# Attention with a quantised feed-forward layer on one core: the last batch in units of half the rows, new tables, and two operations moved to VectorE

**Trace summary.** The page is one execution under the profiler, slowest core; times in us unless marked ns, Lnnn a source line. Parts: engine busy times, 40 slices in busy tenths (PEclk is TensorE's granted clock), DMA queues, the critical chain, the costliest instruction groups (busy, mean ns, idle before and its releaser), DMA issues.

```text
span 729.0 us, 15146 instructions
## 1 busy us (share of the span) xinstructions
PE 553.2 (76%) x5863; PEld 255.3 (35%) x5863; DVE 520.6 (71%) x887; ACT 408.9 (56%) x598; POOL 373.3 (51%) x505
## 2 busy tenths in 40 slices
PE   4275998588798886898789887978888888782633
PEld 2132342233234333444334334334334343331413
DVE  0379888488788876688787867587899775268682
ACT  2310777377576755466576765665667658562320
POOL 4520023000647855555767856364688585623352
PEclk9655999799999997899999999899999999895555
DMA  3394006602210093020130282010300000000000
GB/s 105 74 244 117 2 3 144 162 2 53 74 39 2 17 213 79 1 53 17 37 90 2 52 204 52 2 54 16 82 17 1 4 1 3 15 16 0 0 15 14
DMA packets 34220, 37.88 MB, mean 52 GB/s; under 512 B 6390, under 2 KB 19766, under 8 KB 34150
## 3 DMA queue, kind: packets, MB, share of 16 engines
q1 hardware_dynamic: 33238, 36.39, 20.3%
q10 hardware_dynamic: 912, 0.54, 0.3%
HBM read 19.64 MB, written 16.78 MB: 50 GB/s over the span
## 4 chain that ended last, share of the span: by engine, by line
PE 31%; DVE 26%; POOL 22%; issue 12%; ACT 5%; DMA 3%; SPq 1%; POOLq 0%; DVEq 0%; ACTq 0%
DVE top L865 15%; PE yt_ps L580 8%; PE ring L544 4%; PE ring L561 4%; PE misc L519 3%; POOL hc L1225 2%; POOL hx L1233 2%; POOL hx L1231 2%; PE misc L490 2%; ACT probs L740 2%; POOL hx L1235 2%; PE misc L475 2%; PE ring L531 1%; POOL eg L1289 1%; PE misc L504 1%
## 5 line engine op out<-in xcount | busy, mean ns | idle before, releaser
L865 DVE TENSOR_REDUCE top<-ring 128x2 f32<-128x1024 f32 (+3 forms) x384 | 350.6, 950 | 96.2 <-PE ring L531 61.0
L740 ACT ACTIVATE probs<-ring 128x1024 f32<-128x1024 f32 x288 | 292.2, 1026 | 116.8 <-PE ring L531 75.4
L580 PE MATMUL yt_ps<-probs,v_op 128*32 128x512 f32 (+3 forms) x1536 | 166.4, 522 | 0.6 <-ACT probs L740 0.6
L561 PE MATMUL ring<-q_op,k_op 59*128 59x512 bf16 (+3 forms) x768 | 121.8, 340 | 47.2 <-DVE top L865 30.7
L544 PE MATMUL ring<-k_op,q_op 56*128 56x512 f16 (+3 forms) x768 | 127.2, 354 | 33.8 <-DMA k_op<-scratch_k 17.9
L544 PEld LDWEIGHTS ring<-k_op,q_op 56*128 56x128 bf16 x768 | 38.2, 96 | 150.9 <-issue 92.1
L1284 POOL TENSOR_TENSOR r<-r,yq 128x128 f32<-128x128 f32 x32 | 16.1, 504 | 125.5 <-DVE yq L904 125.5
L561 PEld LDWEIGHTS ring<-q_op,k_op 59*128 59x128 f16 x768 | 37.4, 94 | 113.0 <-issue 57.1
L531 PE MATMUL ring<-ident,mask_s 64*128 64x64 bf16 x1024 | 59.2, 197 | 0.0
L531 PEld LDWEIGHTS ring<-ident,mask_s 64*128 64x128 bf16 x1024 | 47.5, 101 | 16.6 <-issue 4.7
L531 PEld LDWEIGHTS ring<-ident,mask_t 64*128 64x128 bf16 x1024 | 45.8, 98 | 17.1 <-issue 3.3
(11 more groups left out here) (187 smaller groups left out, 780.6 us busy)
## 6 DMA issues: line engine op xcount, KB each, us to landing
q_op<-scratch_q SPq DMA_DIRECT2D x32, 224.0 KB
k_op<-scratch_k SPq DMA_DIRECT2D x32, 224.0 KB
scratch_k<-k_part SPq DMA_DIRECT2D x32, 192.0 KB, 3.2
scratch_q<-q_part SPq DMA_DIRECT2D x32, 128.0 KB, 3.1
scratch_q<-q_part SPq DMA_DIRECT2D x16, 192.0 KB, 3.3
xp<-in_L_attn_x_dram SPq DMA_DIRECT2D x4, 512.0 KB, 4.9
r<-in_L_attn_x_dram SPq DMA_DIRECT2D x8, 256.0 KB, 2.9
out_dram<-z SPq DMA_DIRECT2D x8, 256.0 KB, 2.3
```

The source lines that it names most:

```text
L561: last = nc.tensor.matmul(ring[slot][:, e, at:at + n], k_op[lo:lo + rows, pair, j * P:(j + 1) * P], q_op[lo:lo + rows, pair, (c + 1) * CHU ...
L580: last = nc.tensor.matmul(yt_ps[32 * q:32 * (q + 1), lo:CHUNK], v_op[:, j, 4 * a + q, :], probs[:, (STEPS * a + tile) % P_RING, q % 2, at: ...
L740: nc.scalar.activation(probs[:, n % P_RING, :, :], ring[(2 * n + 1) % 3][:, :, :], ACT.Exp, scale=SCALE).then_inc(t_exp.sem, 1)
L865: last = nc.vector.tensor_reduce(top[:, kc, :, p, i], ring[slot][:, :, at:at + n], AX.X, ALU.max)
```

**Timings so far.**

- time, median of 2 runs: 728.18 us (725.61 to 730.75)
- profiled execution: its own time, its span: 730.79 us, 729.0 us
- TensorE busy: 553.2 us (76%)
- VectorE busy: 520.6 us (71%)
- ScalarE busy: 408.9 us (56%)
- GpSimd busy: 373.3 us (51%)
- chain that ended last: TensorE 31%, VectorE 26%, GpSimd 22%, issue 12%
- mean granted TensorE clock: 0.877

**Task.**

```python
k_eff = (W_dq.T @ W_uq.T @ W_uk).reshape(nh, hs, n_kvl)
v_eff = transpose((W_uv.T @ W_o.T).reshape(n_kvl, nh, hs), (1, 0, 2))
c_kv = x @ W_dkv.T
q_lat = einsum('bqhd,hdl->bhql', (x @ W_dq.T @ W_uq.T).reshape(B, T, nh, hs), k_eff)
attn = softmax(where(causal, einsum('bhql,bkl->bhqk', q_lat, c_kv) / sqrt(hs), -inf))
y = einsum('bhql,hld->bqhd', einsum('bhqk,bkl->bhql', attn, c_kv), v_eff)
x = layernorm(x + y)

def fp4_quant_dequant(x):                       # blocks of 16 along the last dim
    scale = maximum(max(abs(xb)) / 6.0, 1e-12)
    return GRID[searchsorted(MID, abs(xb / scale))] * sign(xb) * scale

def fp4_linear(x, w):
    return einsum('bsk,nk->bsn', fp4_quant_dequant(x), fp4_quant_dequant(w))

h = silu(fp4_linear(x, w_gate)) * fp4_linear(x, w_up)
out = layernorm(x + fp4_linear(h, w_down))
```

**Patch.**

- The last batch is worked in seven units in place of four quads: quad 0 whole, then chunk 0 of quads 1 and 2, chunk 1 of quad 1, chunk 0 of quad 3, chunk 1 of quads 2 and 3. Each unit has its own split, transpose and transfer of the row maxima. The maximum tiles are put in another order so that those of chunk 0 come first.
- The tables of steps are set anew, for the usual batches and for the last one. Steps of the last batch's tables count from its own first step; 72 and up lie behind attention.
- The bound of the gate's exponential (clamp) and the rounding factor (maximum with 1, times a constant) are computed by VectorE in every batch. Before, GpSimd had them, but for the last batch.
- The exponent mask and the widened maximum take immediates in place of broadcast tensors.
- The event lists are built by one function that stages jobs by batch, and all positions are looked up in tables for the two kinds of batch.

```diff
-    S_LIST = [[(i, kc, p, at, n) for i, kc, at, n in tile] for p in range(PAIRS) for tile in (
-        [(3, 0, 0, 4 * P)], [(0, 0, 0, P), (2, 0, P, 3 * P)], [(1, 0, 0, 2 * P), (5, 1, 2 * P, 2 * P)],
-        [(4, 0, 0, 4 * P)], [(5, 0, 0, 4 * P)], [(6, 0, 0, 4 * P)], [(7, 0, 0, 4 * P)],
-        [(4, 1, 0, P), (6, 1, P, 3 * P)], [(7, 1, 0, 4 * P)])]
+    S_LIST = [[(3, 0, p, 0, 4 * P)] for p in range(PAIRS)]
+    S_LIST += [[(0, 0, p, 0, P), (2, 0, p, P, 3 * P)] for p in range(PAIRS)]
+    S_LIST += [[(1, 0, p, 2 * P * p, 2 * P) for p in range(PAIRS)]]
+    S_LIST += [[(i, 0, p, 0, 4 * P)] for i in range(PER, NT) for p in range(PAIRS)]
+    S_LIST += [[(4, 1, p, 0, P), (6, 1, p, P, 3 * P)] for p in range(PAIRS)]
+    S_LIST += [[(5, 1, p, 2 * P * p, 2 * P) for p in range(PAIRS)]]
+    S_LIST += [[(7, 1, p, 0, 4 * P)] for p in range(PAIRS)]
...
+    TILES = (range(0, 5), range(5, STEPS))
+    USUAL = [(a, (0, 1)) for a in range(QUADS)]
+    FINAL = [(0, (0, 1)), (1, (0,)), (2, (0,)), (1, (1,)), (3, (0,)), (2, (1,)), (3, (1,))]
+
+    def units(b):
+
+        return FINAL if b == B - 1 else USUAL
+
+    ORDER, UNIT_END, GROUPS, WEIGH, FREED, LAST_W = {}, {}, {}, {}, {}, {}
+    for b in (0, B - 1):
+        ORDER[b] = [(u, a, t) for u, (a, chunks) in enumerate(units(b)) for c in chunks for t in TILES[c]]
+        UNIT_END[b] = [max(n for n, tile in enumerate(ORDER[b]) if tile[0] == u) for u in range(len(units(b)))]
+        GROUPS[b] = [(a, c) for a, chunks in units(b) for c in chunks]
+        place = {(a, t): n for n, (_, a, t) in enumerate(ORDER[b])}
+        WEIGH[b] = sorted((place[a, w[0]] + W_STEP[k] - w[0], GROUPS[b].index((a, w[1])), k, a)
+                          for k, w in enumerate(W_LIST) for a in range(QUADS))
+        FREED[b] = [max(m + 1 for m, (_, _, k, aa) in enumerate(WEIGH[b]) if aa == a and t in [x for x, _ in W_LIST[k][3].values()])
+                    for _, a, t in ORDER[b]]
+        LAST_W[b] = [max(m for m, w in enumerate(WEIGH[b]) if w[1] == g) for g in range(len(GROUPS[b]))]
...
+    YN, MT, OUT = [4, 2], 2, [0, 0]
...
-        "gate": [4, 9, 18, 24, 30, 36, 43, 50], "up": [6, 13, 19, 27, 34, 37, 47, 52], "clamp": [2, 10, 18, 26, 30, 36, 44, 49],
-        "ln": [5, 11, 19, 28, 30, 39, 46, 51], "sig": [6, 14, 20, 29, 33, 39, 49, 52], "h": [7, 14, 21, 30, 35, 40, 50, 50],
-        "amax": [8, 16, 24, 30, 35, 40, 51, 54], "hinv": [8, 18, 24, 32, 37, 42, 52, 54], "hdiv": [7, 18, 23, 33, 38, 42, 54, 54],
-        "hexp": [11, 20, 26, 33, 39, 42, 54, 56], "hround": [11, 20, 27, 35, 41, 43, 54, 59], "ht": [15, 25, 29, 40, 45, 48, 58, 60],
+        "gate": [4, 8, 18, 24, 30, 36, 41, 48], "up": [6, 14, 22, 27, 32, 37, 42, 50], "clamp": [4, 8, 18, 27, 31, 36, 42, 48],
+        "ln": [5, 15, 22, 28, 31, 39, 45, 49], "sig": [5, 15, 22, 28, 31, 39, 45, 49], "h": [6, 15, 22, 30, 33, 39, 49, 50],
+        "amax": [9, 17, 24, 30, 35, 40, 49, 52], "hinv": [9, 17, 24, 30, 35, 40, 49, 52], "hdiv": [9, 18, 25, 32, 36, 41, 49, 52],
+        "hexp": [11, 21, 26, 33, 39, 41, 51, 53], "hround": [11, 23, 27, 35, 41, 43, 52, 55], "ht": [16, 26, 29, 40, 45, 49, 58, 60],
...
     TAIL_FFN = {
-        "gate": [2, 5, 8, 11, 14, 17, 20, 23], "up": [3, 6, 9, 12, 15, 18, 21, 24], "clamp": [3, 6, 9, 12, 15, 18, 21, 24],
-        "ln": [3, 6, 9, 12, 15, 18, 21, 24], "sig": [3, 6, 9, 12, 15, 18, 21, 24], "h": [4, 7, 10, 13, 16, 19, 22, 25],
-        "amax": [5, 8, 11, 14, 18, 20, 23, 26], "hinv": [6, 9, 12, 15, 18, 21, 24, 27], "hdiv": [6, 9, 12, 15, 18, 21, 24, 27],
-        "hexp": [7, 10, 13, 16, 19, 22, 25, 28], "hround": [8, 11, 14, 17, 20, 23, 26, 29], "ht": [10, 13, 16, 19, 22, 25, 28, 31],
+        "gate": [63, 67, 69, 75, 80, 83, 86, 90], "up": [65, 69, 73, 77, 82, 85, 86, 94], "clamp": [64, 68, 71, 75, 80, 83, 86, 92],
+        "ln": [65, 69, 72, 77, 80, 84, 86, 93], "sig": [65, 69, 72, 77, 82, 84, 86, 93], "h": [66, 70, 73, 77, 82, 85, 89, 95],
+        "amax": [67, 70, 74, 78, 82, 87, 89, 95], "hinv": [67, 71, 74, 78, 83, 87, 89, 95], "hdiv": [68, 71, 74, 78, 83, 87, 89, 95],
+        "hexp": [69, 72, 74, 78, 84, 87, 91, 95], "hround": [69, 72, 74, 78, 85, 87, 92, 97], "ht": [71, 74, 78, 80, 87, 90, 97, 97],
     }
     TAIL_LAST = {
-        "x1t": [1, 12], "down": [20, 20, 32, 32],
+        "x1t": [61, 80], "down": [86, 86, 103, 103],
     }
     TAIL_NORM = {
-        "lnstat0": 4, "lnstat1": 4, "lnmean": 4, "lnrstd": 4, "lnnorm": 5, "xamax": 6, "xinv": 6, "xdiv": 6, "xexp": 7, "xround": 7,
+        "lnstat0": [52, 76], "lnstat1": [52, 76], "lnmean": [54, 76], "lnrstd": [54, 77], "lnnorm": [55, 77], "xamax": [55, 79], "xinv": [56, 79],
+        "xdiv": [57, 79], "xexp": [57, 79], "xround": [58, 79],
     }
     TAIL_NORM2 = {
-        "zstat0": [21, 33], "zstat1": [21, 33], "zmean": [21, 33], "zrstd": [21, 33], "znorm": [22, 34],
+        "zstat0": [86, 108], "zstat1": [86, 103], "zmean": [86, 108], "zrstd": [86, 110], "znorm": [87, 110],
     }
...
+    for b in range(B):
+        for g, (a, c) in enumerate(GROUPS[kind_of(b)]):
+            end = WEIGH[kind_of(b)][LAST_W[kind_of(b)][g]][0]
+            stage(b, end + OUT[c], "out", g)
+            stage(b, end + YN[c], "yn", g)
+        for u, end in enumerate(UNIT_END[kind_of(b)]):
+            stage(b, end - STEPS - LEAD + MT, "mt", u)
+        for kind, steps in NEXT.items():
+            for c, at in enumerate(steps):
+                stage(b, at - BODY, kind, c)
+        if b < B - 1:
+            for kind, steps in [*FFN.items(), *LAST.items(), *NORM2.items()]:
+                for k, at in enumerate(steps):
+                    stage(b, at + BODY, kind, k)
+            for kind, steps in NORM.items():
+                for c, at in enumerate(steps):
+                    stage(b, at + BODY * c, kind, c)
+        else:
+            for table in (TAIL_FFN, TAIL_LAST, TAIL_NORM, TAIL_NORM2):
+                for kind, steps in table.items():
+                    for k, at in enumerate(steps):
+                        stage(b, at, kind, k)
...
+            def max_rows_in(b, u):
+
+                a, chunks = units(b)[u]
+                sp.wait_ge(mt_cp.sem, mt_cp.at(b, u))
+                if chunks == (1,):
+                    sp.wait_ge(t_mm.sem, t_mm.at(b, UNIT_END[kind_of(b)][units(b).index((a, (0,)))]))
...
-                nc.vector.tensor_tensor(hc[:, n, :, :].rearrange("p n k -> p (n k)").bitcast(U32), hx[:, n, :, :].rearrange("p n k -> p (n k)").bitcast(U32),
-                                        exponent[:, :].to_broadcast([P, FF]), ALU.bitwise_and).then_inc(he_v.sem, 1)
+                nc.vector.tensor_scalar(hc[:, n, :, :].bitcast(U32), hx[:, n, :, :].bitcast(U32), EXPONENT, None, ALU.bitwise_and).then_inc(he_v.sem, 1)
+                dve.wait_ge(he_v.sem, he_v.at(b, t))
+                nc.vector.tensor_scalar(hc[:, n, :, :], hc[:, n, :, :], 1.0, ROUND, ALU.max, ALU.mult).then_inc(hc_v.sem, 1)
...
-                nc.vector.scalar_tensor_tensor(h_wide[:, n, :], h_amax[:, n, :], DOWN / 6.0, least[:, :].to_broadcast([P, FB]),
-                                               ALU.mult, ALU.max).then_inc(hw_v.sem, 1)
+                nc.vector.tensor_scalar(h_wide[:, n, :], h_amax[:, n, :], DOWN / 6.0, DOWN * 1e-12, ALU.mult, ALU.max).then_inc(hw_v.sem, 1)
...
-            def end_clamp(t):
+            def clamp(b, t):
                 n = t % 2
-                dve.wait_ge(g_exp.sem, g_exp.at(B - 1, t))
-                nc.vector.tensor_scalar(eg[:, n, :], eg[:, n, :], EXP_TOP, None, ALU.min).then_inc(end_e.sem, 1)
+                dve.wait_ge(g_exp.sem, g_exp.at(b, t))
+                nc.vector.tensor_scalar(eg[:, n, :], eg[:, n, :], EXP_TOP, None, ALU.min).then_inc(e_v.sem, 1)
 
...
-            def rounded(dst, magic, sc_, ready, s0, s1, s2, s3, b, k):
+            def rounded(dst, magic, sc_, ready, s1, s2, s3, b, k):
 
                 pool.wait_ge(ready.sem, ready.at(b, k))
-                nc.gpsimd.tensor_scalar(magic, magic, 1.0, ROUND, ALU.max, ALU.mult).then_inc(s0.sem, 1)
-                pool.wait_ge(s0.sem, s0.at(b, k))
-                up_and_back(dst, magic, sc_, s1, s2, s3, b, k)
-
-            def up_and_back(dst, magic, sc_, s1, s2, s3, b, k):
-
...
-            def clamp(b, t):
-                n = t % 2
-                pool.wait_ge(g_exp.sem, g_exp.at(b, t))
-                nc.gpsimd.tensor_scalar(eg[:, n, :], eg[:, n, :], EXP_TOP, None, ALU.min).then_inc(e_p.sem, 1)
```

More of the change, by code:

```diff
@@ L134, in build @@
     }
[L135 to L142, removed]
@@ L143, in build, with stage @@
-    tail = [(TAIL_YN, "yn", -1, QUADS * NC - 1)] + [(at, kind, -1, 1) for kind, at in TAIL_NORM.items()]
-    for table in (TAIL_FFN, TAIL_LAST, TAIL_NORM2):
-        tail += [(at, kind, -1, n) for kind, steps in table.items() for n, at in enumerate(steps)]
+    schedule = [[[] for _ in range(BODY)] for _ in range(B + 1)]
+    def stage(b, at, kind, k):
+        if b + at // BODY >= 0:
+            schedule[b + at // BODY][at % BODY].append((kind, b, k))
```

(115 more changed lines are left out.)

110 lines of the change are left out of this document (43 added, 67 removed).

**Forecast.** The prediction took TensorE, ScalarE and VectorE together to hold the body, and a chain of small operations the tail. It summed 728 - 37 (tail) + 7 (moved work) - 5 (body) = 693 us and predicted 694, range 680 to 709.

**After the run.** The kernel now needs 3.6% less time.

The changed kernel takes 701.73 us (median of 11 runs, 698.56 to 706.06), the kernel before beside it 728.83 us (10 runs). The ratio is 0.9644, 95% interval 0.961 to 0.9679: 27 us faster.

The account below looks back on a forecast made before the run.

Parts of the forecast that it names:

- 97 of 729 us come after attention: Tail of the kernel before: last weighting at 631.6 us, then a chain of small operations, mostly VectorE and GpSimd.
- The remaining tail: Work left behind attention after the change: transpose 13, four tiles 29, down projection 5.2, end 8, leftovers 5; 60 us.
- The price of the units: Last steps of attention: moved work is not free, as TensorE and ScalarE are already three quarters busy; 7 us added.
- 5 us, new tables included: Body: GpSimd loses about 61 of 373 us, but TensorE waited for its rounding only now and then; 5 us gained.
- The price on VectorE: Body: VectorE takes over clamp and factors at some 0.3 to 0.4 us each, 15 us or more.
- What it got back: VectorE regains about as much as the moved operations cost, from the exponent (0.66 us each before) and the wide maximum.
- The reason for the other side: VectorE waits 1.5 us for ScalarE's exponential in each of 24 tiles; tail's gain halved, about 745 us; slower 0.02.
- The tail's gain: Behind attention: 60 us in place of 97, as norm, transpose and three of four feed-forward tiles move under attention; 37 off.

**Why the prediction was right in its number and wrong in its reasons.**

The forecast was 694 us (680 to 709), faster; the kernel took 701.7 us, 27 us less than before. The main cause of the gain is the new tables of steps, which say at which step each side job stands in the engines' order: with little else than these tables exchanged the kernel went from 722.8 to 686.5 us. The sum of the forecast gave them and all the rest of the body 5 us.

**The parts, each measured.** In order from the kernel before (730.5 us; the parts were not all run on one chip, and it took 728.8 to 730.7 beside them): immediates, that is constants inside the instruction, in place of broadcast tensors 722.8 (-7.7); new job tables 686.5 (-36.4); new order of maximum tiles and weighting steps 681.3 (-5.1, no sure difference); clamp and factor moved to VectorE 691.1 (+9.7); the last batch in seven units 701.7 (+10.7, or 13 by the ratios to the kernel before on the same chip). The units and the two moved operations together cost 20 us; tables, order and immediates give 49. These are the prices in this order of steps. With the old tables moving clamp and factor brought 6 us on top of the immediates (716.6 and 722.8 us, within the noise) and did not cost 10, and the units were run only with both operations on VectorE.

**The step that failed: "97 of 729 us come after attention".** The forecast took the weighting at 631.6 us, the last one on the chain of waits, for the last of the program. The chain holds only what ended last; attention went on beside it. The last probability tile of the kernel before ended at 645.7 us, so the tail was 83 us, not 97. The remaining tail was forecast at 60 us and measured 65.6. The tail gave 17 us, where the forecast had 37.

**The price of the units: 7 us forecast, 25 measured.** With the last batch worked as before and all else as changed, attention of that batch took 121.5 us; in seven units it took 146.4. The forecast charged 7 us for the work moved under "the last steps of attention". The price is not only there. Here is the batch cut behind its 54th step of 72; the norm of the first half, the first of the moved work, stands at steps 52 to 58, its feed-forward tiles from 63 on (window: length, then PE, PEld, DVE, ACT, POOL busy, clock, DMA). In seven units:

```profile
487.70:601.10 113.40, 94.18 (x1017) 41.37 (x1019) 86.67 (x157) 75.52 (x112) 57.04 (x91) 0.94 0.06 16
601.10:634.10 33.00, 26.88 (x253) 12.31 (x249) 19.03 (x51) 23.66 (x37) 15.39 (x20) 0.95 0.03 9
```

and worked as before:

```profile
483.70:583.40 99.70, 89.66 (x1021) 39.38 (x1025) 86.14 (x150) 73.90 (x110) 52.96 (x79) 0.98 0.07 17
583.40:604.80 21.40, 20.10 (x240) 9.36 (x236) 7.10 (x27) 18.85 (x24) 9.43 (x14) 1.00 0.06 15
```

The last 18 steps took 11.6 us more, 6.8 of it TensorE's busy time: this is what the forecast put at 7. The first 54 steps took 13.7 us more and hold almost none of the moved work. There only the order of the units, the three more sets of row maxima and their transfers differ, and the forecast had no term for them. For the moved work itself: it does not fill idle time of its own accord, it stands in the order of each engine, and what is behind it waits. The clearest place is the norm and quantisation of the first half, a chain of small operations. VectorE around 605 us of the changed kernel (start us, us, operation):

```profile
604.08 1.42 DVE L1047 TENSOR_TENSOR x<-r,mv 128x512 f32<-128x512 f32 x1 [1.73 <-POOL rstd L1270]
605.53 1.31 DVE L1049 TENSOR_TENSOR x<-x,rstd 128x512 f32<-128x512 f32 x1
...
611.37 0.69 DVE L1066 TENSOR_TENSOR xq<-xq,x_sc 128x512 f32<-128x512 f32 x1
...
612.65 0.29 DVE L962 TENSOR_TENSOR yq<-misc,inv 128x128 f32<-128x128 f32 x1
618.55 0.69 DVE L1098 TENSOR_TENSOR z<-misc,x 128x512 f32<-128x512 f32 x1 [5.61 <-PE misc L584]
```

and TensorE beside it:

```profile
613.00 1.09 PE L563 MATMUL misc<-ident,xq 128*128 128x128 f32 x4 [3.57 <-DVE yq L962]
...
614.76 3.75 PE L584 MATMUL misc<-wd_t,h_t 128*128 128x128 f32 x24
```

The attention output's product (yq) frees the shared bank of PSUM, the memory that TensorE writes its results to, which the next transpose needs, and it stands behind 8 us of norm and quantisation. TensorE waits 3.6 us, then a down projection of 3.75 us follows, and the probability tiles of steps 61 and 62 come 6.0 and 4.2 us after their neighbours, where about 2 is usual. That explains some 6 of the 25 us. The chain is long also because its first two operations ran beside GpSimd: 1.42 and 1.31 us, where the same two of the second half took 0.69 each at 645.57, with GpSimd idle. Two other waits, both in the first 36 steps and for the transfers of row maxima, looked like 9.5 us more; with the transposes of those maxima five steps later the waits were gone and the kernel took 702.2 us, the same. The rest of the 25 us is not pinned to one wait. TensorE's busy time rose by 10.9 us in the batch at a clock of 0.94 in place of 0.99; 4.5 of these lie in the first 54 steps, which have nearly the same matmuls, and so are for the most part the slower clock.

**The body, "5 us, new tables included": half right.** The argument was that TensorE waited for GpSimd's rounding only now and then. Relieving GpSimd indeed brought little or nothing: 6 us within the noise with the old tables, and with the new ones it cost 9.7 us; there GpSimd had room for 101 us of work in a batch of 139.5 us. But the body as a whole gained 31 us in its first three batches, through another door. Each engine works through its list in order, so a job whose input is late holds up everything behind it; and nearly all side jobs share one PSUM bank. With the old tables TensorE waited up to 3.1 us at a time in batches 1 and 2, and was idle 50.1 of 310.4 us; with new tables and the same operations it waited at most 1.6 us and was idle 29.1 of 281.6. Batch 2 went from 153.6 to 139.3 us. Which of the moved jobs gave how much no run separates. The forecast rested on no row of the body's waits; it priced the operations in the body and took the tables for an adjunct to them.

**The clock joins in.** The 1464 matmuls of batch 2 took 134.0 us at a granted clock of 0.94 in the kernel before, 128.0 at 0.98 with the immediates alone, and 125.0 at 1.00 (2.4 GHz throughout) with the new tables and tile order as well. So 9 of the 21 us of that batch are matmul time, but 6 of the 9 came with the immediates, under the old tables. In the tail of the kernel before, where single matmuls stand between long chains, the clock was 0.60. The Trainium skill, "TensorE: Matmul & The Clock Gate", section "What's actually happening", has the engine at either 1.2 or 2.4 GHz by how busy it has been. The stages before and after the change agree: the clock rose in batches 1 and 2 and in the tail, where TensorE's idle time fell by 9.9, 9.3 and 6.5 us, and it fell from 0.97 to 0.94 in the last batch, where the idle time rose by 7.4 us. Which of the two brought the other no run here separates.

**The price on VectorE: 0.3 to 0.4 us each forecast, 0.42 and 0.53 measured.** The medians were right, 344 ns for both, but the longest took 741 and 1072 ns. So the means from the second batch to the end of attention are 0.42 and 0.53 us, some 23 us for 24 tiles where the forecast had "15 us or more". What it got back was less than forecast: the exponent fell from 0.66 to 0.44 us and the wide maximum from 0.37 to 0.27, some 10 us over 32 tiles. Here are two long operations and a short one, then what GpSimd did at these times. VectorE:

```profile
600.11 0.94 DVE L1038 TENSOR_SCALAR hc<-hx 128x352 uint32<-128x352 uint32 x1
601.08 0.98 DVE L1040 TENSOR_SCALAR hc<-hc 128x352 f32<-128x352 f32 x1
...
608.92 0.43 DVE L1004 TENSOR_SCALAR xc<-xq 128x512 uint32<-128x512 uint32 x1
```

and GpSimd at the same times:

```profile
599.91 0.94 POOL L1275 TENSOR_TENSOR hx<-hx,hc 128x352 f32<-128x352 f32 x1
600.93 0.94 POOL L1277 TENSOR_TENSOR hx<-hx,hc 128x352 f32<-128x352 f32 x1
...
613.02 0.45 POOL L1328 TENSOR_TENSOR r<-r,yq 128x128 f32<-128x128 f32 x1 [5.04 <-DVE yq L962]
```

With GpSimd idle 512 elements took 0.43 us; beside it 352 took 0.94 and 0.98. The Trainium skill, "SBUF — State Buffer", section "Who interferes with whom", says that a VectorE operation in a mode with two ports, which `tensor_scalar` can enter, and one of GpSimd shut each other out for the length of an instruction. The trace agrees roughly: from 600.11 to the end of GpSimd's operation at 600.85 are 0.74 us, and with the 0.34 us that the operation takes alone that makes 1.08 where 0.94 was measured; the second comes to 1.13, measured 0.98.

**The reason for the other side** (VectorE waiting 1.5 us for ScalarE's exponential in each of 24 tiles) was not what the placement cost: in batches 1 and 2 the clamp waited 0.4 us for it in all. What grew was VectorE's own time, 7.2 us more in batch 2 beside 4.6 us more of the batch; that the one made the other is likely, not shown.

So the right number is luck, of errors that met. The tail's gain was forecast 20 us too large and its price 18 us too small; the body gained 38 us (31 in the first three batches, and 7 in the last before the units' price) where the sum had 5, 33 too little. With 1.4 us that the start lost, that leaves the sum some 6 us too fast.

**What to carry to other kernels.**

Take the end of a stage from the last instruction of its kind, not from its last one on the chain of waits, and cut both traces at the same count of such instructions before explaining a difference. Where engines work through fixed lists that share buffers, the places of side jobs in the lists can be worth more than the jobs' own durations: list the longest waits of the engine that sets the pace, and price new tables by these. Moving work from a tail into a busy stage is to be charged with what it delays there, and moving an operation to a faster engine need not pay where the slower one was not late.

**What the runs showed of the hardware that was not expected.**

Giving the exponent mask on 352 elements an immediate in place of a broadcast operand took it from 656 to 456 ns on average and from 519 to 336 at the median. The same for an operation on 22 elements left it where it was (182 and 178 ns at the median); its mean, 370 and 375 ns, is twice that, and fell to 274 ns in the changed kernel, where GpSimd had 66 us less to do.

The three single-input operations on 352 elements took 336 to 344 ns at the median and up to 1.07 us; the two long ones looked at ran beside GpSimd. Two operations with two inputs of 512 elements took 1.42 and 1.31 us beside GpSimd and 0.69 us each with GpSimd idle.
